# Attention layers of a twelve-layer kernel: output products in other steps, four experts ahead of the last chunk, and the last sums of causal layers turned on the chip

### Which function is being tuned?

```python
def _L1_ffn_ref(x, ln_g, ln_b, wq, wk, wv, wo, gate_w, w1, b1, w2, b2):
    H, MB = 32, 2
    ...
    att = jnp.einsum('bqhd,bkhd->bhqk', q, k) / np.float32(np.sqrt(hd))
    p = jax.nn.softmax(att, axis=-1)
    o = jnp.einsum('bhqk,bkhd->bqhd', p, v).reshape(B, S, D) @ wo + x
    xf = o.reshape(-1, D)
    tpe = xf.shape[0] // (MB * E)
    xe = xf.reshape(MB, E, tpe, D)
    h = jax.nn.gelu(jnp.einsum('metd,edf->metf', xe, w1) + b1[None, :, None, :], approximate=False)
    y = jnp.einsum('metf,efd->metd', h, w2) + b2[None, :, None, :]
    return y.reshape(B, S, D)
...
def _L1_attn_ref(x, wq, wk, wv, wo):
    ...
    scores = jnp.where(causal, scores, -jnp.inf)
    attn = jax.nn.softmax(scores, axis=-1)
    o = jnp.einsum('hbqk,hbkd->hbqd', attn, v)
    o = o.transpose(1, 2, 0, 3).reshape(b, s, D_V)
    return jnp.einsum('bsd,de->bse', o, wo)
...
    x = x + 0.5 * _L1_ffn_ref(_layernorm(x), ...)   # layer f1
    x = x + _L1_attn_ref(_layernorm(x), ...)        # layer a1, causal
    x = x + 0.5 * _L1_ffn_ref(_layernorm(x), ...)   # layer f2
    x = x + 0.5 * _L2_ffn_ref(_layernorm(x), ...)
    x = x + _L2_attn_ref(_layernorm(x), ...)        # layer a2, causal
```

### What was edited?

In the last unit, the output products of chunks 0 and 1 go into the last eight steps: steps 8 to 15 of 16 in f1 and f2, steps 4 to 11 of 12 (as before) in a1 and a2.

In f1 and f2 the first four experts, which need chunks 0 to 2's rows only (expert e < 4 takes tokens of chunks 0 and 2), run ahead of chunk 3's product; VectorE's order is rearranged to match, chunk 3's denominators get a buffer of their own, and the experts get semaphores of their own.

In a1 and a2 chunk 3's sums of the first 12 heads (96 rows of 128) are loaded ahead of the last unit's second row of maxima, `put_max(u, par, 1)`, and divided in the last unit. The last four heads' sums are not stored: TensorE transposes them from SBUF, VectorE divides them, TensorE transposes them back, ScalarE copies them, and their product is accumulated on that of the 96 rows.

```diff
@@ sync: stores and loads
+                    if ahead1 or double:
+                        store(u, 1)
                     if ahead1 and not ahead2:
 
                         sp.wait_ge(s.ost0, 64 * (UNITS - 1) + 1)
                         sp.wait_ge(s.ost1, 64 * (UNITS - 1) + 1)
                         load_sums(0)
                         load_sums(1)
+                        if not double:
+                            load_sums(3, EARLY_ROWS)
...
-                sp.wait_ge(s.ost1, 64 * UNITS + 1)
-                load_sums(3)
+                if double:
+                    sp.wait_ge(s.ost1, 64 * UNITS + 1)
+                    load_sums(3)
+            QUOTIENTS = [0, 1, 2, 3] if double else [0, 1, 3, 2]
+            OUT_BANK = (0, 1, 0, 6 if double else 1)
@@ tensor
+                    elif ch == 3:
+                        nc.tensor.matmul(at, num[0:EARLY_ROWS, tn], wp[0:EARLY_ROWS, 3, :], start=True, stop=False)
+                        return
...
+                def last_heads():
+
+                    pe.wait_ge(s.sread, 32 * UNITS)
+                    pe.wait_ge(s.ocp, 2 * UNITS + 1)
+                    for n in range(TPC):
+                        last = nc.tensor.transpose(ps[:, 2, n * P:(n + 1) * P], osb[:, 1, n * P:(n + 1) * P],
+                                                   ident[:, :])
+                    last.then_inc(s.lt, 1)
+                    pe.wait_ge(s.ln, 1)
+                    for n in range(TPC):
+                        last = nc.tensor.transpose(ps[:, 3, n * P:(n + 1) * P], turned[:, n, :], ident[:, :])
+                    last.then_inc(s.lb, 1)
+                    pe.wait_ge(s.lc, 1)
+                    for n in range(TPC):
+                        out_project(3, n)
+                        last = nc.tensor.matmul(ps[:, OUT_BANK[3], n * P:(n + 1) * P],
+                                                last_num[:, n * P:(n + 1) * P], wp[:, 3, :], start=False, stop=True)
+                    last.then_inc(s.y, 1)
...
-                        if u == UNITS - 1 and 4 <= at < 4 + 2 * TPC:
-                            out_project((at - 4) // TPC, (at - 4) % TPC)
+                        if u == UNITS - 1 and at >= NS - 2 * TPC:
+                            out_project((at - NS + 2 * TPC) // TPC, (at - NS + 2 * TPC) % TPC)
...
-                for ch in range(2, CHUNKS):
-                    for n in range(TPC):
-                        out_project(ch, n)
+                for n in range(TPC):
+                    out_project(2, n)
+                if not double:
+                    last_heads()
 
                 if double:
-                    pe.wait_ge(s.x, CHUNKS)
                     def up(e):
+                        pe.wait_ge(s.x, 3 if e < TPC else 4)
...
                     up(0)
-                    for e in range(EXPERTS):
+                    for e in range(TPC - 1):
+                        up(e + 1)
+                        dn(e)
+                    for n in range(TPC):
+                        out_project(3, n)
+                    dn(TPC - 1)
+                    up(TPC)
+                    for e in range(TPC, EXPERTS):
                         if e + 1 < EXPERTS:
                             up(e + 1)
                         dn(e)
@@ scalar
+                else:
+                    act.wait_ge(s.lb, 1)
+                    nc.scalar.activation(last_num, ps[:, 3, :], ACT.Copy).then_inc(s.lc, 1)
@@ vector
+                def divide_last():
+                    at = ps[:, 2, :].rearrange("p (n j c) -> p n j c", n=TPC, j=GROUP)
+                    dve.wait_ge(s.lt, 1)
+                    t.settle(dve, nc.vector.reciprocal(last_rec, at[:, :, :, hd]))
+                    nc.vector.tensor_tensor(
+                        turned[:, :, EARLY_ROWS:D].rearrange("p n (j d) -> p n j d", j=GROUP), at[:, :, :, 0:hd],
+                        last_rec.unsqueeze(3).to_broadcast([P, TPC, GROUP, hd]), ALU.mult).then_inc(s.ln, 1)
...
+                if double:
+                    for ch in range(CHUNKS):
+                        last = outer_apply(dve, s, ch)
+                    t.settle(dve, last)
+                    quotient(0)
+                    quotient(1)
+                    projected(0)
+                    add_bias()
+                    quotient(2)
+                    projected(1)
+                    projected(2)
+                    add_expert(0)
+                    add_expert(1)
+                    quotient(3)
+                    add_expert(2)
+                    projected(3)
+                    for e in range(3, EXPERTS):
+                        add_expert(e)
...
+                else:
+                    t.settle(dve, nc.vector.memset(turned, 0.0))
+                    quotient(0)
+                    quotient(1)
+                    quotient(3, EARLY_ROWS)
+                    quotient(2)
+                    projected(0)
+                    dve.wait_ge(s.x, 1)
+                    ahead_stats(dve, s, t, CHUNKS, after)
+                    ahead_apply(dve, s, CHUNKS, after)
+                    projected(1)
+                    divide_last()
+                    projected(2)
+                    projected(3)
```

More of the change, by code:

```diff
@@ L683, in attention @@
             num, den = xnT, hid2
+            last_den = arena[:, ops_at + 4 * SLOTS * SEQ // 2:ops_at + 4 * SLOTS * SEQ // 2 + CHUNK]
+            EARLY_ROWS = D - rows4
+            if not double:
+                rest = rot.rearrange("p m n t -> p (m n t)")
+                turned = rest[:, 0:CHUNK].rearrange("p (n d) -> p n d", n=TPC)
+                last_num = rest[:, CHUNK:2 * CHUNK]
+                last_rec = rest[:, 2 * CHUNK:2 * CHUNK + TPC * GROUP].rearrange("p (n j) -> p n j", n=TPC)
             s = sems(tag, "we tab stats rstd rstd1 xn tp xT vec pool proj rope cut0 rem1 cut1 cut2 qfirst kfirst qst0 kst0 qst1 kst1 opsA "
                           "vps vcp ops0 ops1 ops2 kneg vset vx s sread mtp mcp mps ml0 ml1 mst0 mst1 st ex msk "
-                          "av ocp ost0 ost1 nl0 nl1 nl2 nl3 oT y x up gel tri")
+                          "av ocp ost0 ost1 nl0 nl1 nl2 nl3 oT y x up gel tri ye xe lt ln lb lc")
             diagonal = [n for n, (qc, kb, _) in enumerate(steps) if not full and kb >= 4 * qc]
@@ L760, in unit @@
                         put_max(u + 1, (par + 1) % 3, 0)
-                    store(u, 1)
+                    if ahead1 or double:
+                        store(u, 1)
                     if ahead1 and not ahead2:
@@ L767, in unit, with load_sums @@
                         load_sums(1)
-                def load_sums(ch):
+                        if not double:
+                            load_sums(3, EARLY_ROWS)
+                def load_sums(ch, rows=D):
                     b, half = divmod(ch, 2)
@@ L774, in load_sums @@
                     r = slice(ch * CHUNK, (ch + 1) * CHUNK)
-                    sp.dma_start(num[:, r], src[:, 0:hd, :]).then_inc(sums_loaded[ch], 16)
-                    sp.dma_start(den[:, r], src[:, hd:hd + 1, :].to_broadcast([heads, hd, CHUNK]))\
+                    h = rows // hd
+                    sp.dma_start(num[0:rows, r], src[0:h, 0:hd, :]).then_inc(sums_loaded[ch], 16)
+                    sp.dma_start(den_of(ch)[0:rows], src[0:h, hd:hd + 1, :].to_broadcast([h, hd, CHUNK]))\
                         .then_inc(sums_loaded[ch], 16)
@@ L848, in sync, with den_of @@
                 loops(unit)
-                sp.wait_ge(s.ost1, 64 * UNITS + 1)
-                load_sums(3)
+                if double:
+                    sp.wait_ge(s.ost1, 64 * UNITS + 1)
+                    load_sums(3)
+            def den_of(ch):
+                return last_den if double and ch == 3 else den[:, ch * CHUNK:(ch + 1) * CHUNK]
+            QUOTIENTS = [0, 1, 2, 3] if double else [0, 1, 3, 2]
+            OUT_BANK = (0, 1, 0, 6 if double else 1)
             def loops(unit):
@@ L962, in out_project @@
                     if n == 0:
-                        pe.wait_ge(s.oT, ch + 1)
-                        if ch >= 2:
+                        pe.wait_ge(s.oT, QUOTIENTS.index(ch) + 1)
+                        if OUT_BANK[ch] < 2 and ch >= 2:
                             pe.wait_ge(s.x, ch - 1)
-                    at = ps[:, ch % 2, n * P:(n + 1) * P]
+                    at = ps[:, OUT_BANK[ch], n * P:(n + 1) * P]
                     tn = slice(ch * CHUNK + n * P, ch * CHUNK + (n + 1) * P)
@@ L1076, in dn @@
                         if e >= 2:
-                            pe.wait_ge(s.x, CHUNKS + e - 1)
+                            pe.wait_ge(s.xe, e - 1)
                         for m in range(2):
@@ L1083, in dn @@
                                                         start=f == 0, stop=f == FT - 1)
-                        last.then_inc(s.y, 1)
+                        last.then_inc(s.ye, 1)
                     pe.wait_ge(s.we, 48)
                     up(0)
-                    for e in range(EXPERTS):
+                    for e in range(TPC - 1):
```

(28 more changed lines are left out.)

### Where does the old version spend its time?

The page is one execution under the profiler, slowest core; times in us unless marked ns, Lnnn a source line. Parts: engine busy times, 40 slices in busy tenths (PEclk is TensorE's granted clock), DMA queues, the critical chain, the costliest instruction groups (busy, mean ns, idle before and its releaser), DMA issues. The chain is left out here.

```text
span 3051.4 us, 43992 instructions
## 1 busy us (share of the span) xinstructions
PE 2722.9 (89%) x16108; PEld 1061.9 (35%) x16156; DVE 2292.8 (75%) x2994; ACT 1830.6 (60%) x3729; POOL 530.3 (17%) x847
## 2 busy tenths in 40 slices
PE   5989898999999998789968999999987889968778
PEld 2447443122222222533322222222225533326336
DVE  5466555999999995577758999999973767755893
ACT  2212323588888886446645888888874746646203
POOL 0000001101100110122312111011001322322671
PEclk9997999799999998889987999999998989989889
DMA  3210122300000000221113000000000221110000
GB/s 114 84 61 2 53 87 60 113 19 20 20 20 20 20 11 24 76 62 48 39 33 135 20 20 19 17 17 19 20 18 21 69 65 42 39 32 28 0 0 15
DMA packets 72256, 120.79 MB, mean 40 GB/s; under 512 B 16993, under 2 KB 44129, under 8 KB 68874
## 3 DMA queue, kind: packets, MB, share of 16 engines
q1 hardware_dynamic: 72042, 117.98, 12.0%
HBM read 94.45 MB, written 23.48 MB: 39 GB/s over the span
## 5 line engine op out<-in xcount | busy, mean ns | idle before, releaser
L1306 DVE TENSOR_REDUCE arena<-ps 128x1 f32<-128x1024 f32 (+7 forms) x1536 | 1567.6, 1064 | 215.7 <-PE ps L934 137.7
L1184 ACT ACTIVATE arena<-ps 128x512 f32<-128x512 f32 (+3 forms) x2816 | 1382.6, 572 | 389.9 <-PE ps L996 339.2
L928 PE MATMUL ps<-arena 61*128 61x512 bf16 (+4 forms) x2816 | 940.8, 382 | 40.2 <-DVE arena L1306 14.8
L996 PE MATMUL ps<-arena 64*128 64x512 bf16 (+4 forms) x2768 | 738.2, 373 | 69.8 <-ACT arena L1184 41.3
L954 PE MATMUL ps<-arena 128*32 128x512 f32 (+3 forms) x5632 | 716.7, 581 | 0.6 <-POOL arena L1265 0.3
L996 PEld LDWEIGHTS ps<-arena 64*128 64x128 bf16 (+1 forms) x2816 | 206.9, 95 | 788.4 <-ACT arena L1184 553.4
L928 PEld LDWEIGHTS ps<-arena 61*128 61x128 bf16 (+1 forms) x2816 | 260.9, 96 | 343.1 <-DVE arena L1306 283.2
L347 PE MATMUL ps<-xnT,moe_up 128*128 128x512 f32 x448 | 215.5, 606 | 0.0
L1234 POOL TENSOR_TENSOR arena<-arena,ones 16x128 bf16<-16x128 f32 x96 | 42.7, 445 | 952.0 <-ACT arena L1169 901.7
L463 ACT ACTIVATE arena<-ps 128x512 f32<-128x512 f32 x112 | 66.6, 597 | 206.9 <-PE ps L347 206.9
L533 DVE TENSOR_TENSOR arena<-arena,ps 128x512 f32<-128x512 f32 x112 | 76.6, 686 | 147.3 <-ACT arena L463 120.6
(11 more groups left out here) (227 smaller groups left out, 2504.9 us busy)
## 6 DMA issues: line engine op xcount, KB each, us to landing
arena<-m_w SPq DMA_DIRECT2D x40, 256.0 KB, 3.1
arena<-f_q SPq DMA_DIRECT2D x60, 144.0 KB
arena<-f_k SPq DMA_DIRECT2D x180, 48.0 KB
arena<-in_w SPq DMA_DIRECT2D x4, 2048.0 KB
arena<-a_q SPq DMA_DIRECT2D x14, 576.0 KB
arena<-a_k SPq DMA_DIRECT2D x42, 192.0 KB
a_q<-arena SPq DMA_DIRECT2D x44, 96.0 KB, 2.0
a_k<-arena SPq DMA_DIRECT2D x44, 96.0 KB, 2.0
```

The lines of the kernel that those rows point to most:

```text
L928: last = nc.tensor.matmul(at[:, k0 // CHUNK, 0:n], score_rows(Qop[par], j, slice(q0, q0 + P)), score_rows(Kop[par], j, slice(k0, k0 + n)), ...
L996: nc.tensor.matmul(ps[:, ring_bank(item), off:CHUNK], shifted_rows(Kop[par], j, slice(kb * P, (kb + 1) * P)), shifted_rows(Qop[par], j, sl ...
L1184: nc.scalar.activation(pr[:, (at % 2) * 4 + j, off:CHUNK], ps[:, ring_bank(item), off:CHUNK], ACT.Exp).then_inc(s.ex, 1)
L1306: nc.vector.tensor_reduce(mq[:, half, j * 4 + qb:j * 4 + qb + 1], src, AXX, ALU.max).then_inc(s.sread, 1)
```

### What were the times without the change?

| what | value |
|---|---|
| time, median of 3 runs | 3053.76 us (3047.24 to 3057.17) |
| the profiled execution: its time, its span | 3053.12 us, 3051.4 us |
| TensorE matmul, busy | 2722.9 us (89%) |
| VectorE, busy | 2292.8 us (75%) |
| ScalarE, busy | 1830.6 us (60%) |
| GpSimd, busy | 530.3 us (17%) |
| mean granted TensorE clock | 0.94 |

### What happened to the run time?

The kernel now needs 1.7% less time.

The kernel takes 2998.88 us (median of 4 runs, 2997.12 to 2999.70), against 3050.5 us for the kernel before (4 runs, 3045.82 to 3057.17): a ratio of 0.9833, 95% interval 0.9819 to 0.9847. That is 51.6 us less, and 9 us under the forecast of 3008, within its range.

A forecast was written before the change was run, and what follows sets the result against it. TensorE was taken as busy 89% of the span, its waits for quotients and sums from DRAM ending the stretches. f1 and f2 save 39 us, causal layers 9: 48 us, 3006; with a little given back 3008 us, range 2996 to 3026.

The forecast's parts named there:

- The last unit's products: Last unit of f1 and f2: from step 8 on the quotients are ready, all 10.5 us lost come back in each.
- Experts ahead of chunk 3: End of f1 and f2: experts start 12.7 us earlier, 3.7 us lost again, net 9 us in each.
- the give-back: Among the experts of f1 and f2: chunk 3's product, a short quotient wait and the drained pipeline cost 3.7 us.
- The causal layers: a1 and a2: shorter tail less longer wait for the last maxima, net 4.7 us each, 9 together.
- The tail from the last copy to the last addition: End of a1: new chain of transposes, division, copy and products takes 7.5 us instead of 14.2, 6.7 saved.
- The longer wait for the maxima: Causal layers: two more loads ahead, 0.375 more bytes, lengthen TensorE's 7.02 us wait by up to 2.6 us, taken as 2.
- The sum: Whole kernel: 39 us from f1 and f2 and 9 from the causal layers, 48 us saved, giving 3006 us.
- reserve: Whole kernel: a little given back for anything overlooked, moving the forecast from 3006 to 3008 us.
- The way to a slower result: Experts of f1 and f2: low clock costs some 25 us each beyond stalls returned, about 3095 us; chance of slower 0.02.

### Why was the prediction right?

The main cause of the 51.6 us is that TensorE no longer stands idle, and no longer runs at half clock after it, in the two full attention layers (f1 and f2). In f1 it waited 4.50 us for the first quotient of the last unit and 8.91 us for that of chunk 3, and the granted clock was 0.56 and 0.57 behind these waits; now the waits are none and 0.99 us, and the clock is 1.00. The two layers are 20.1 and 19.3 us shorter, and the undoings name the two halves: with the output products put back into steps 4 to 11 alone f1 and f2 took 7.0 and 8.8 us more (the kernel 3021.04 us); with the experts put behind chunk 3 again alone, 11.3 and 9.7 us more (the kernel 3026.25 us). The kernel after would be at 3002.2 us on the chip of these runs, by its ratio. The two halves make 18.3 of f1's 20.1 us and 18.5 of f2's 19.3; the rest is not assigned, and VectorE's new order of additions was not undone by itself. Timeline of f1, before: the transpose of the last maxima in step 4, chunk 2's first product, the last addition.

```profile
1171.96 0.28 PE L942 MATMUL ps<-ident,arena 128*16 128x128 f32 x1
...
1217.66 0.49 PE L969 MATMUL ps<-xnT,wproj 128*128 128x128 f32 x2
...
1261.60 0.42 DVE L1409 SCALAR_TENSOR_TENSOR x<-ps,x 128x256 f32<-128x256 f32 x1 [1.36 <-PE ps L1081]
```

After the change the same transpose is this one; chunk 2's first product starts at 1200.72, and the last addition ends at 1235.49.

```profile
1165.74 0.28 PE L960 MATMUL ps<-ident,arena 128*16 128x128 f32 x1
```

**The last unit's products (forecast: 10.5 us in each of f1 and f2).** The forecast read a wait of 4.50 us for the first quotient and slow steps after it, and held that from step 8 on nothing would be waited for. f1 gained 10.7 us between the maxima's transpose in step 4 and chunk 2's first product (45.70 to 34.98 us), f2 9.1 us (44.05 to 34.98). With the products in steps 6 to 13, where the quotient is just ready, f1 and f2 took as long as in the kernel after, to within 0.1 us. The wait is the firm half: 4.49 and 4.50 us in f1 and f2 before, 4.50 in both with the products put back. The low clock behind it is not: from the first to the eighth product, less seven steps of 3.03 us, it cost 6.0 us in f1 and 4.4 in f2 before, 2.3 and 4.4 with the products put back. The forecast took f1's 10.5 for f2 as well, where by the same reckoning it was 8.9; that the sum for f1 and f2 came out all the same is in part luck, because the next part gave more than forecast.

**Experts ahead of chunk 3 (forecast: 12.7 us earlier, 3.7 us given back, net 9).** In f1 the experts start 12.6 us earlier after chunk 2's first product (15.53 to 2.93 us), and from there to the last addition's end it is 9.6 us less (44.36 to 34.77), so the give-back is 3.0 us, not 3.7: 0.99 us of waiting for the quotient, and about 2 us of chunk 3's product. In f2 the same stretch took 9.9 us less (44.64 to 34.77).

**The causal layers (forecast: 6.7 us off the tail, 2 us more waiting, net 4.7 each).** a1 and a2 gained 3.0 and 5.1 us; with their ends alone put back they took 4.8 and 5.0 us more (the kernel 3013.3 us). One term was off, and one was near for a wrong reason. The tail from the last copy to the last addition, a new chain of transposes, division and products, takes 8.97 us in a1, not 7.5, against 14.17 before: after two short waits of TensorE (1.65 and 0.69 us) its last eight products run at the low clock, 3.78 us, where eight such products took 2.06 at the full clock in f1. The longer wait for the maxima came out at 1.72 us in a1 and 1.25 in a2, but the forecast scaled it by the bytes of the loads ahead. What grew is the time that SyncE takes to issue two more of them, by 1.72 us in both layers; from the issue of the maxima's store to that of their load it took no longer, 4.36 us instead of 4.38 in a1 and 3.80 instead of 4.27 in a2. The Trainium skill, page "DMA: Bandwidth & Descriptors", section "Queues, rings and completion order", says that each DMA engine takes up the descriptors of a ring in the order of the ring. That fits a maxima store and load that are 4.4 us apart behind the loads and as little as 1.40 us apart elsewhere in a2, but these runs do not isolate it.

**The sum (forecast 48 us, less 2 as a reserve).** The four layers gave 47.6 us in the two profiled executions. Beside the reserve, the point's distance of 9 us from the result has two sources that the forecast did not have: the median of before was 3053.76 when the forecast was made and 3050.5 with one run more (3.3 us of the 9), and the layers that the change leaves alone scatter. The retention layer took 121.68 us in the one execution of before that was profiled, and 114.2 to 117.1 us in the five of kernels with the change or parts of it. Whether before always takes so long there cannot be told from one execution, so some 4 us of the gain (51.6 less 47.6) stay without an owner.

The way to a slower result, a clock that stays low through denser work, did not come: the granted clock is 1.00 through the last unit's eight steps and the experts. Its price in the forecast, 25 us in each of f1 and f2 beyond what the stalls return, does not come out of the rows either: in f1 of before the experts took 28.8 us at the full clock (1233.19 to 1262.02), so half the speed would add at most about as much, and less the 19.5 us returned some 9 us would be left in each (an estimate).

### What carries over to other kernels?

Price a wait of TensorE at its length and at the slow work behind it, and price the second part as a range: here 4.5 us of waiting for a quotient cost 6.8 to 10.5 us in four instances of the same code. Work that needs a result from another engine or from DRAM belongs so late that the result is there (step 6 was as good as step 8 here), and work that needs less of it (here four of eight experts) belongs into the gap. A load moved ahead of a small urgent transfer on the same issuing engine can delay it by its own issue time: two loads of about 0.8 us each made the wait behind them 1.72 us longer in one layer here and 1.25 in another, and their bytes added nothing to it.

### What did the runs show of the hardware?

The granted clock stayed at its low level, half the full one, under a TensorE that the profile shows without a pause. In the retention layer, which streams small float32 matmuls, these are the windows of the same 20 us of the layer, of before:

```profile
252.00:272.00 20.00, 20.00 (x236) 15.97 (x238) 10.72 (x22) 4.77 (x8) 0.00 (x0) 0.50 0.01 2
```

and of after:

```profile
252.65:272.65 20.00, 20.00 (x330) 17.50 (x331) 12.66 (x26) 6.15 (x10) 0.00 (x0) 0.89 0.01 2
```

TensorE is busy for 20.00 us in both, in identical code, and got through 236 matmuls at a granted clock of 0.50 in one and 330 at 0.89 in the other. In both, TensorE had last waited for 1.48 us, some 9 us before the window. The layer's length follows the clock: 121.68 us and 114.24 us. The other four profiled executions bear it out: at 0.89 in this window the layer took 114.2 and 114.3 us, at 0.73 twice 117.0 to 117.1. How long the clock stayed low behind the same waits thus differed from one execution to the next, and it moved the span here nearly as much (7.4 us) as the change did in both causal layers together (8.2 us).
